# A fused decoder layer: the first K product ahead of x, and a last output product in column halves with a plain float32 ffn behind it

**Profile.** The page is one execution under the profiler, slowest core; times in us unless marked ns, Lnnn a source line. Parts: engine busy times, 40 slices in busy tenths (PEclk is TensorE's granted clock), DMA queues, the critical chain, the costliest instruction groups (busy, mean ns, idle before and its releaser), DMA issues.

```text
span 165.8 us, 2864 instructions; the slowest of 8 cores (165.0 to 165.8 us)
## 1 busy us (share of the span) xinstructions
PE 149.7 (90%) x1060; PEld 129.3 (78%) x1060; DVE 104.2 (63%) x168; ACT 77.5 (47%) x198; POOL 76.1 (46%) x69
## 2 busy tenths in 40 slices
PE   0289978999799999999999999999999999599972
PEld 0137957898499996598999999989898988488562
DVE  0304549886948571775410377766565899989973
ACT  3101179773929604206101519755362939656410
POOL 4200054160505240648930023576585799979540
PEclk9999999999999999999999999999999999999999
DMA  6899999999879999999999999999999400000001
GB/s 140 225 301 335 346 348 349 336 335 357 276 221 325 341 355 330 284 279 319 281 326 366 340 321 341 344 305 354 382 299 313 157 0 0 4 0 2 0 0 63
DMA packets 11934, 41.46 MB, mean 250 GB/s; under 512 B 1568, under 2 KB 1952, under 8 KB 11536
## 3 DMA queue, kind: packets, MB, share of 16 engines
q1 hardware_dynamic: 11920, 41.28, 76.6%
HBM read 41.01 MB, written 0.26 MB: 249 GB/s over the span
## 4 chain that ended last, share of the span: by engine, by line
PE 79%; DVE 11%; DMA 4%; issue 2%; ACT 1%; SPq 0%; DVEq 0%; ACTq 0%
PE bank L329 35%; PE bank L318 6%; DVE WL L229 4%; DMA ring<-in_wSQ 4%; PE bank L308 4%; PE bank L482 4%; PE bank L456 4%; PE bank L301 3%; PE bank L304 3%; PE bank L289 3%; PE bank L501 3%; PE bank L495 3%; PE bank L498 3%; PE bank L467 2%; DVE WL L908 2%
## 5 line engine op out<-in xcount | busy, mean ns | idle before, releaser
L229 POOL TENSOR_TENSOR WL<-ring,WH 128x512 fp32r<-128x512 f32 x32 | 45.7, 1451 | 50.0 <-ACT WH L565 50.0
L229 DVE TENSOR_TENSOR WL<-ring,WH 128x512 fp32r<-128x512 f32 x32 | 35.2, 1133 | 1.8 <-ACT WH L565 1.8
L565 ACT ACTIVATE WH<-ring 128x1024 fp32r<-128x1024 f32 x32 | 31.8, 1049 | 0.0
L329 PEld LDWEIGHTS bank<-cT,ring 128*128 128x128 f32 x256 | 29.4, 192 | 1.5 <-issue 1.3
L329 PE MATMUL bank<-cT,ring 128*128 128x128 f32 x256 | 30.0, 275 | 0.0
L329 PE MATMUL bank<-xT,ring 128*128 128x128 f32 x256 | 29.7, 275 | 0.0
L329 PEld LDWEIGHTS bank<-xT,ring 128*128 128x128 f32 x256 | 29.4, 192 | 0.3
L968 POOL TENSOR_TENSOR cP<-cP,crec 128x512 f32<-128x512 f32 x8 | 8.7, 1086 | 24.1 <-DVE crec L854 24.0
L565 ACT ACTIVATE KT<-bank 128x512 f32<-128x512 f32 x8 | 4.8, 597 | 23.2 <-PE bank L329 23.2
L598 ACT ACTIVATE sP<-sP,smax 128x128 f32<-128x128 f32 x32 | 12.4, 391 | 3.0 <-DVE smax L719 3.0
L642 ACT ACTIVATE cP<-cP,cmax 128x128 f32<-128x128 f32 x32 | 12.4, 391 | 2.4 <-DVE cmax L846 2.4
(11 more groups left out here) (118 smaller groups left out, 225.0 us busy)
## 6 DMA issues: line engine op xcount, KB each, us to landing
ring<-in_wK SPq DMA_DIRECT2D x16, 512.0 KB, 13.4
ring<-in_wV SPq DMA_DIRECT2D x16, 512.0 KB, 12.8
ring<-in_wQ SPq DMA_DIRECT2D x16, 512.0 KB, 13.7
ring<-in_wO SPq DMA_DIRECT2D x16, 512.0 KB, 15.2
pb<-in_posbias SPq DMA_DIRECT2D x2, 1024.0 KB, 15.4
ring<-in_wSQ SPq DMA_DIRECT2D x2, 512.0 KB, 7.5
ring<-in_wSO SPq DMA_DIRECT2D x2, 512.0 KB, 16.7
ffn_w<-in_ffn SPq DMA_DIRECT2D x1, 1024.0 KB, 18.6
```

The lines of the kernel that those rows point to most:

```text
L229: e_.tensor_tensor(chunk(WL[j % SETS], e, n), chunk(r, e, n), chunk(WH[j % SETS], e, n).bitcast(F32), ALU.subtract)\
L329: i = mm(chunk(out, h, P), chunk(r, e)[:, h * P:(h + 1) * P], chunk(rhs, e, P), start=(e, h) == (0, 0), stop=(e, h) == (EC - 1, GH - 1))
L565: return nc.scalar.activation(dst, src, ACT.Copy)
```

**Old kernel.**

| what | value |
|---|---|
| time, median of 3 runs | 168.32 us (168.18 to 168.68) |
| profiled execution: its time | 167.77 us |
| profiled execution: its span, slowest core | 165.8 us |
| TensorE matmuls busy | 149.7 us (90%) |
| VectorE busy | 104.2 us (63%) |
| ScalarE, GpSimd busy | 77.5 us (47%), 76.1 us (46%) |
| loaded | 41.46 MB, mean 250 GB/s |
| first five of 40 slices, GB/s | 140, 225, 301, 335, 346 |
| TensorE's waits for data of 0.9 us or more | 6.5 (first row), 1.7 (PT), 1.2 (wSQ), 1.0 (kT), 0.9 (sPT), 0.9 (row at the end) |

**Computes.**

```python
x = x + attn(layernorm(x))                  # 32 query heads, 8 kv heads of 16, rope, causal
h = layernorm(x)
x = x + h + xattn(rmsnorm(h) * ln_weight, ctx, mask, position_bias)   # 32 heads of 128
z = layernorm(x)
x = x + z @ weight.T + bias + lora(z)       # one of 3 adapters, by the sequence's number
```

**Patch.**

1. K0 is loaded first (the context and then the first chunk of K0, then x, a second chunk, the constants, the rest), and TensorE runs three quarters of the K0 product ahead of the transposes of x, the last quarter behind them. K products now run two ahead of V products.
2. The layer norm weight of the cross attention is applied while x is brought back from its transposition, from a column in the constants. The position bias is loaded in eight pieces in place of two.
3. VectorE's and GpSimd's low parts of O5 to O7 stand at other places of their order.
4. The last output product (group 7) goes by column halves into two other banks. The sum of groups 0 to 6 is added to the residual ahead of it. The transposed first half is made between its passes, and the ffn is a plain float32 product, begun with the first half of the rows. The splits of the ffn weight and of the transposed row are gone.

```diff
+PROJ = [("K", 0), ("K", 1)]
+for _g in range(GROUPS):
+    PROJ = PROJ + [("K", _g + 2)] * (_g + 2 < GROUPS) + [("V", _g)]
+PROJ = PROJ + [("Q", g) for g in range(GROUPS)]
...
+LOADS = [("K", 0), ("SQ", 0), ("SKV", 0), ("K", 1)]
...
+            sp.dma_start(cT[:], ctxt).then_inc(s_ctx, 16)
+            sp.dma_start(chunk(first, 0), loads["K"][0][0][:, 0:D]).then_inc(s_first, 16)
             sp.dma_start(acc[:], x).then_inc(s_x, 16)
+            sp.dma_start(chunk(first, 1), loads["K"][0][0][:, D:2 * D]).then_inc(s_ring[0][0], 16)
             sp.dma_start(cst[:], consts).then_inc(s_const, 16)
+            sp.dma_start(first[:, 2 * D:4 * D], loads["K"][0][1]).then_inc(s_ring[0][1], 16)
...
-            pe.wait_ge(s_const, 16)
-            pe.wait_ge(xn_done, 1)
-            transposes(row, bJ, EC, x_t)
+            for e in range(EC):
+                if e == 0:
+                    pe.wait_ge(s_first, 16)
+                elif e < EC - 1:
+                    pe.wait_ge(s[e - 1], loaded)
+                else:
+                    pe.wait_ge(s_const, 16)
+                    pe.wait_ge(xn_done, 1)
+                    transposes(row, bJ, EC, x_t)
+                for h in range(GH):
+                    i = mm(chunk(bP[0], h, P), chunk(first, e)[:, h * P:(h + 1) * P], chunk(cT, e, P),
+                           start=(e, h) == (0, 0), stop=(e, h) == (EC - 1, GH - 1))
...
             plain_product(bW[:], ("SQ", 0), xT, p_sq)
             plain_product(bO[:, 0:2 * P], ("SKV", 0), xT, p_skv)
-            project("K", 0)
             self_turn()
+            project("K", 1)
             s_scores(0)
...
+            for i, b in enumerate(bLAST):
+                c = slice(i * D // 2, (i + 1) * D // 2)
+                for h in range(GH):
...
+                    mm(b[:, c], chunk(OTH[last % 2], h, P), chunk(H, h)[:, c], start=h == 0, stop=False)
+                for h in range(GH):
...
+                    mm(b[:, c], chunk(OTL[last % 2], h, P), chunk(H, h)[:, c], start=False, stop=False)
+                if i == 1:
+                    pe.wait_ge(xn_done, 3)
+                    transposes(row[:, 0:2 * P], bT, 2, x_t)
+                for h in range(GH):
...
+                    y = mm(b[:, c], chunk(OTH[last % 2], h, P), chunk(L, h)[:, c], start=False, stop=h == GH - 1)
+                y.then_inc(c_half, 1)
...
+            def ffn_product(rows):
+                pe.wait_ge(out_evac, rows + 1)
+                for i in range(2):
+                    c = slice(i * D // 2, (i + 1) * D // 2)
+                    for e in range(2 * rows, 2 * rows + 2):
+                        y = mm(bY[i][:, c], chunk(xT, e, P), chunk(ffn_w, e)[:, c], start=e == 0, stop=e == EC - 1)
...
+            ffn_product(0)
+            pe.wait_ge(xn_done, 4)
+            transposes(row[:, 2 * P:4 * P], bank[7], 2, x_t)
...
             mm(bSUM[:], ones[:], wsum, start=True, stop=True).then_inc(f_sum, 1)
...
+            ffn_product(1)
...
             c_probs_out(last - 2)
+            low(dve, v, ("O", 5), 0, w_lo_dve)
             c_reciprocal(last - 1)
             c_add_max(last)
+            low(dve, v, ("O", 5), 2, w_lo_dve)
...
-            for e in range(EC):
-                dve.wait_ge(weff_hi, e // 2 + 1)
-                v.tensor_tensor(chunk(FL, e), chunk(ffn_w, e), chunk(FH, e).bitcast(F32), ALU.subtract).then_inc(weff_lo, 1)
...
-            late = [(), (("O", 0),), (("O", 1),), (("O", 2),), (("O", 3),), (("O", 5),), (), (("O", 6), ("O", 7))]
+            late = [(), (("O", 0),), (("O", 1),), (("O", 2),), (("O", 3),), (), (("O", 5),), (("O", 6), ("O", 7))]
```

More of the change, by code:

```diff
@@ L37 @@
 LROWS = LOW + RANK
-PROJ = [(k, g) for g in range(GROUPS) for k in "KV"] + [("Q", g) for g in range(GROUPS)]
+PROJ = [("K", 0), ("K", 1)]
+for _g in range(GROUPS):
+    PROJ = PROJ + [("K", _g + 2)] * (_g + 2 < GROUPS) + [("V", _g)]
+PROJ = PROJ + [("Q", g) for g in range(GROUPS)]
 KQ = [p for p in PROJ if p[0] != "V"]
-LOADS = [("SQ", 0), ("SKV", 0)] + PROJ[:2 * GROUPS - 4] + [("SO", 0)] + PROJ[2 * GROUPS - 4:2 * GROUPS + 4]
+LOADS = [("K", 0), ("SQ", 0), ("SKV", 0), ("K", 1)]
+for _g in range(GROUPS):
+    LOADS = LOADS + [("SO", 0)] * (_g == 4) + [("V", _g)] + [("K", _g + 2)] * (_g + 2 < GROUPS)
+LOADS = LOADS + [("Q", g) for g in range(4)]
 for _g in range(GROUPS):
@@ L54, with build @@
 C_SINQ, C_COSK, C_SINK = C_COSQ + SD, C_COSQ + 2 * SD, C_COSQ + 3 * SD
-NCONST = C_COSQ + 4 * SD
-def build(nc, x, ctxt, loads, posbias, mask, lnw, ffn, ffn_bias, lora, starts, consts, out):
+C_LNW = C_COSQ + 4 * SD
+NCONST = C_LNW + EC
+def build(nc, x, ctxt, loads, posbias, mask, ffn, ffn_bias, lora, starts, consts, out):
     with ExitStack() as ctx:
@@ L70, in build @@
         bOT, bOUT, bL = bank[5], bank[6], bank[7]
+        bLAST, bY = (bank[5], bank[1]), (bank[0], bank[2])
         acc = sb("acc", [P, D])
@@ L94, in build @@
         ps.close()
-        pb = [sb(f"pb{i}", [P, GROUPS // 2 * D]) for i in range(2)]
+        pb = [sb(f"pb{g}", [P, D]) for g in range(GROUPS)]
         st6 = sb("st6", [P, 18])
@@ L139, in build @@
             "x_loaded", "consts_loaded", "ctx_loaded", "small_loaded", "lora_loaded"))
-        s_lnw, s_bias, s_mask, s_ffn = (sem(n) for n in ("lnw_loaded", "bias_loaded", "mask_loaded", "ffn_loaded"))
-        s_pb = [sem(f"posbias_loaded{i}") for i in range(2)]
+        s_bias, s_mask, s_ffn = (sem(n) for n in ("bias_loaded", "mask_loaded", "ffn_loaded"))
+        s_pb = [sem(f"posbias_loaded{g}") for g in range(GROUPS)]
+        s_first = sem("first_k_chunk_loaded")
         s_out = sem("out_stored")
@@ L235, in _ @@
         def _(sp):
+            first = slot(LOADS[0])[0]
+            sp.dma_start(cT[:], ctxt).then_inc(s_ctx, 16)
+            sp.dma_start(chunk(first, 0), loads["K"][0][0][:, 0:D]).then_inc(s_first, 16)
             sp.dma_start(acc[:], x).then_inc(s_x, 16)
+            sp.dma_start(chunk(first, 1), loads["K"][0][0][:, D:2 * D]).then_inc(s_ring[0][0], 16)
             sp.dma_start(cst[:], consts).then_inc(s_const, 16)
+            sp.dma_start(first[:, 2 * D:4 * D], loads["K"][0][1]).then_inc(s_ring[0][1], 16)
             for i, (kind, g) in enumerate(LOADS):
+                if i == 0:
+                    continue
                 if i >= RING:
@@ L406, in self_turn_sums @@
                 transposes(rx, bJ, GR, o_t)
-            pe.wait_ge(s_const, 16)
-            pe.wait_ge(xn_done, 1)
-            transposes(row, bJ, EC, x_t)
+            first, s, loaded = slot(("K", 0))
+            pe.wait_ge(s_ctx, 16)
+            for e in range(EC):
[10 more added lines that the diff above has]
+                           start=(e, h) == (0, 0), stop=(e, h) == (EC - 1, GH - 1))
+            i.then_inc(proj_done, 1)
             pe.wait_ge(x_out, 1)
@@ L413, in _ @@
             plain_product(bO[:, 0:2 * P], ("SKV", 0), xT, p_skv)
-            project("K", 0)
             self_turn()
+            project("K", 1)
             s_scores(0)
+            project("K", 2)
+            s_probs_t(0)
             project("V", 0)
-            project("K", 1)
-            s_probs_t(0)
-            project("V", 1)
             s_probs_t(1)
-            project("K", 2)
+            project("K", 3)
             s_scores(1)
             s_probs_t(2)
+            project("V", 1)
+            s_probs_t(3)
+            project("K", 4)
+            s_probs_t(4)
+            s_values(0)
             project("V", 2)
[L426 to L429, removed]
+            s_probs_t(5)
+            project("K", 5)
+            s_probs_t(6)
             project("V", 3)
[L431 to L434, removed]
             s_probs_t(7)
-            project("K", 5)
+            project("K", 6)
             s_values(1)
             self_turn_sums()
-            project("V", 5)
+            project("V", 4)
             pe.wait_ge(o_norm, 1)
             plain_product(bW[:], ("SO", 0), soT, p_so)
-            project("K", 6)
-            project("V", 6)
+            project("K", 7)
+            project("V", 5)
             pe.wait_ge(xn_done, 2)
             transposes(row, bJ, EC, x_t)
-            project("K", 7)
+            project("V", 6)
             project("V", 7)
@@ L533, in _ @@
             c_output(last - 1, 1)
[L534 to L539, removed]
+            H, L = split_of(("O", last))
+            for i, b in enumerate(bLAST):
+                c = slice(i * D // 2, (i + 1) * D // 2)
+                for h in range(GH):
+                    if i == 0 and h % 2 == 0:
+                        pe.wait_ge(c_ohi, GROUPS + h // 2)
+                        wait_high(pe, ("O", last), h // 2)
+                    mm(b[:, c], chunk(OTH[last % 2], h, P), chunk(H, h)[:, c], start=h == 0, stop=False)
+                for h in range(GH):
+                    if i == 0 and h % 2 == 0:
+                        pe.wait_ge(c_olo, GROUPS + h // 2)
+                    mm(b[:, c], chunk(OTL[last % 2], h, P), chunk(H, h)[:, c], start=False, stop=False)
```

(125 more changed lines are left out.)

52 lines of the change are left out of this document (18 added, 34 removed).

**Predicted.** The prediction took TensorE to set the time at both places changed (busy for 90% of the span). Its terms, 2.4 + 0.4 + 1.2 + 0.6 = 4.6 us less, some perhaps returning as waits, gave 164.0 us, range 162.3 to 166.3.

**After the run.** New time over old: 0.990, so faster.

The changed kernel takes 166.92 us (median of 10 runs, 166.42 to 168.12); the kernel before took 168.70 us beside it. The ratio is 0.990 (95% interval 0.988 to 0.992): 1.7 us less, where 4.3 us less had been forecast. The profiled execution took 166.9 us (167.77 before). Ratios are taken from runs in the faster of the two states that a program on eight cores shows here, so they can differ a little from those of the medians.

What follows compares the result with a forecast made beforehand.

Steps and rivals of the forecast that it cites:

- The end: Last groups and ffn: 1.2 us from the wait for PT and 0.6 us behind the last output product, 1.8 us.
- The prologue: At the start, K0 goes ahead as the slow beginning; Q and KV end at 17.3 us, not 19.7: 2.4 us gained.
- The wait for kT and the order of K and V: After the first products, the K1 product partly fills TensorE's 1.0 us wait for kT: 0.4 us gained.
- The wait for PT: Near the end, DVE's O5 lows move behind its PT copy, ending TensorE's 1.74 us wait; GpSimd's lows press: 1.2 us.
- The ffn behind the last output product: After the last output product, half the ffn covers the second residual half: 4.8 us instead of 5.4, 0.6 us gained.
- The way to a slower kernel: Wq lands at 13.9 us, Q and KV stay slow, GpSimd's late lows eat the end's gain: 169.8 us; slower 0.08.

Runs made afterwards that it cites:

- the start alone: New order of loads and products at the start, with the end and low-part places of the kernel before, against that kernel: 172.89 us, ratio 0.984.
- the end alone: Old start with the new end (low parts of O5 to O7, halved last output product, plain ffn), against the kernel before: 175.00 us, ratio 0.998.

**Why the prediction was wrong.**

**Main cause.** The forecast was 164.0 us (162.3 to 166.3), and 166.92 us was measured. The direction was right, the size was not: of 4.6 us summed up, 1.7 came. The measured time lies 0.6 us above the range, and the largest part of what is missing was forecast for the start. With the first K product (K0) moved ahead, the Q product was to begin when its weights, Wq, had landed, at 12 us. Wq did land at 11.4 to 12.6 us in seven of eight cores. But TensorE, which works in program order, was still at K0: its first chunk landed at 5.9 to 7.1 us, its first 24 of 32 passes took 4.7 to 6.2 us with the gaps, and the Q product began at 12.1 to 14.6 us. So the first products, done at 19.2 to 19.7 us in all cores before, were done at 17.5 to 20.0 us after: 1.0 us earlier in the median of the cores and 0.3 us later in the slowest one, whose time counts. From that point each core needs about 145.1 us, where it needed 145.8 to 146.1. The end, forecast at 1.8 us, gave 0.4 to 0.7 us of that, mainly because a wait of 1.74 us that was taken away came back as 1.58 us elsewhere. On a second chip the start alone gave a ratio to the kernel before of 0.984 (0.978 to 0.991), the end alone 0.998 (0.994 to 1.002); among cores at one granted clock there, 0.947 to 0.952, the start alone took 1.8 us off the mean span, the end alone 0.9 us, both 2.4 us.

**The prologue, forecast 2.4 us.** This is the step that failed. It took Wq's landing, 12 us, as the one thing that starts the Q product, in all cores alike, and put the time that K0 itself needs at nothing. Half of its mechanism was right: TensorE's first passes run at about half the later pace (eight passes of K0 in 2.05 us, later 1.06 us), and this slow beginning fell on K0, so that Q and KV ran in 5.4 us (forecast 5.3, before 7.3); in the fastest core the Q product began at 12.11 us and KV was done at 17.49 (forecast 17.3). But that same slow pace made K0 late. In core 1 the Q product began at 14.63 us, 2 us after Wq had landed. In six cores it began 0.5 to 2.1 us after Wq's landing, in one within 0.2 us of it, and only in core 5 did TensorE wait for Wq, which landed at 14.3 us there. The 12 us itself does not follow from the forecast's figures: 140 and 225 GB/s over 4.1 us each make 1.5 MB by 8.2 us, and the other 0.8 MB at 301 GB/s would be there at 10.9 us. That the landing came near 12 us was luck, as far as the text shows.

Loading x first, so that it landed at 3.4 to 4.0 us, did not help (ratio 0.987 beside 0.983 for the changed kernel, both on the second chip), so x, which lands 4.8 us later than before, is not the cause. With five products of zeros ahead of K0 and one sum on GpSimd moved, K0 ran at the full pace in most cores, eight passes in 1.16 us instead of 2.05, and yet the latest core began its Q product at 14.46 us, after 1.33 us of waiting for Wq. So slow pace and loads are two limits of nearly one height in the latest core, and taking away one brought out the other there.

The Trainium skill says, on its page "TensorE: Matmul & The Clock Gate" (What's actually happening), that the array's default is the reduced clock and that activity releases it, at a point that varies from run to run. The trace agrees that the point varies: with the same program the first 24 passes of K0 took 4.70 us in one core and 5.72 us in another of one execution, each in one unbroken row of the timeline. The Trainium skill's page "DMA: Bandwidth & Descriptors" (Queues, rings and completion order) says that each engine takes descriptors in the order of its ring. The landings fit that: x came at 8.65 us behind K0's first chunk (7.14), and at 3.65 us when it was issued first.

**The wait for kT and the order of K and V, forecast 0.4 us.** Right in size: from the end of the first products to the attention values of group 5 core 1 needs 2.09 us less, of which 1.74 are the wait for PT, so 0.35 us are left. That it came out so close has some luck in it. TensorE's wait for kT (0.98 us) went altogether and not in part, and so did waits of 0.94 and 0.56 us after it; others of 0.52, 0.82 and 0.52 us came.

**The wait for PT, forecast 1.2 us net.** TensorE's wait for VectorE's copy of PT, the transposed probabilities, went, all 1.74 us. The forecast saw that GpSimd's low parts of O5 would press on the last groups, but put only 0.5 us on it. They stand ahead of an addition to the column sum of the ffn weight (1.81 us) and this ahead of the normalisation of group 7, on which the last transposes wait: 1.58 us came back, 0.2 us stayed. Moving this addition alone behind the last low parts took the stretch from the values of group 5 to the end of TensorE's work from 20.94 to 19.68 us in four cores, 1.26 us, at the same granted clock of 1.00.

**The ffn behind the last output product, forecast 0.6 us.** The stretch behind that product was right to the tenth: 4.8 us, 5.4 before (though the forecast's terms, 1.7, 0.4, 0.9 and 1.7, add up to 4.7). But the forecast took the length of the last output product itself for given. By halves it needs every low part of O7 within its first half, waits 0.44 us for GpSimd, has two transposes between its passes, and takes 3.92 us instead of 3.49. So 0.2 us are left.

**The way to a slower kernel.** It was forecast as Wq at 13.9 us, with Q and KV still slow, and GpSimd's late low parts eating the gain at the end. The late landing did occur (Q began at 14.48 us behind Wq in one core), and the gain at the end was eaten almost whole (1.58 of 1.74 us); the slow pace in Q and KV did not come in any core of the changed kernel's trace.

**What to carry to other kernels.**

When work is moved ahead of the critical product, add up the moved work too: when its own loads land and how long it takes at the pace of that moment. In-order TensorE makes the product wait for all of it; here that cost up to 2 us beyond the landing of the product's own weights. Where cores run apart and the slowest counts, cost a load-bound start by its latest core: here the median core gained 1.0 us in its first stage and the slowest none. Where the granted clock differs between runs, compare cores at one clock besides the times. When a wait goes, look on each engine's queue for the next instruction that the same consumer needs, and put what is needed last (here a column sum) behind what is needed first.

**What the runs showed of the hardware.**

An early first chunk bought nothing. In one execution, where K0's first chunk landed at 4.71 us and the others came after gaps of 1.12 and 0.49 us, all 24 passes ran at the slow pace (8 in 2.04 to 2.08 us) and the Q product began at 14.69 us; where it landed at 7.34 us and no gap followed, at 13.23 us. Over the traces of the four kernels that have this order of loads and no products of zeros, eight cores had the first chunk before 5 us and began the Q product at 12.4 to 14.7 us, 13.7 us in the mean; nine had it after 6.9 us and began at 12.9 to 14.6 us, 13.5 us in the mean.

The slow pace does not show in the granted clock, which stands at 1.00 in the first stretches; it is read from the passes' durations (eight in 2.05 us, later in 1.06 us). The loads have a lull there too, in the table by stretches of core 1 after (of the last three columns the first is the granted clock, the last GB/s):

```profile
4.00:6.00 2.00, 0.00 (x0) 0.00 (x0) 0.00 (x0) 0.27 (x1) 0.00 (x0) 1.00 0.46 79
6.00:8.00 2.00, 0.86 (x4) 0.89 (x5) 0.00 (x0) 0.00 (x0) 0.00 (x0) 1.00 0.92 333
```

Between 4 and 6 us the eight cores moved 79 to 202 GB/s (121 to 193 before), and 322 to 388 in the next 2 us. Before, x and the constants had landed ahead of this lull or early in it (3.3 to 4.7 us); now x and K0 land behind it (5.8 us and later). What makes it was not tried.
